# Reordering the second routing: the choice of batch 0 in one run, its scatters ahead of other roots, sums and moments split

**Profile.** The page is one execution under the profiler, slowest core; times in us unless marked ns, Lnnn a source line. Parts: engine busy times, 40 slices in busy tenths (PEclk is TensorE's granted clock), DMA queues, the critical chain, the costliest instruction groups (busy, mean ns, idle before and its releaser), DMA issues. The chain is left out here.

```text
span 572.7 us, 12193 instructions
## 1 busy us (share of the span) xinstructions
PE 485.8 (85%) x3504; PEld 346.6 (61%) x3505; DVE 393.4 (69%) x1306; ACT 241.6 (42%) x492; POOL 324.5 (57%) x372
## 2 busy tenths in 40 slices
PE   5996998999999996898999189899689839989990
PEld 2453544554644633887999135557557628989990
DVE  5987688878888877674446746965878777544464
ACT  1443567766766782433445033210034304344440
POOL 2635368965237568557564587228234675786552
PEclk9996699999999998899999679999889966999996
DMA  6461112244343302445436100000000012432254
GB/s 172 118 177 35 37 57 95 69 119 137 99 128 110 93 15 58 133 113 124 102 103 184 53 1 0 1 0 1 1 0 2 33 43 70 102 92 81 74 165 117
DMA packets 46521, 44.55 MB, mean 78 GB/s; under 512 B 13141, under 2 KB 39952, under 8 KB 46448
## 3 DMA queue, kind: packets, MB, share of 16 engines
q1 hardware_dynamic: 39104, 31.75, 20.4%
q0 software_dynamic: 4544, 9.35, 4.8%
q10 hardware_dynamic: 2816, 2.76, 2.0%
HBM read 30.11 MB, written 15.12 MB: 79 GB/s over the span
## 5 line engine op out<-in xcount | busy, mean ns | idle before, releaser
L1321 ACT ACTIVATE store<-ps 128x512 f32<-128x512 f32 x160 | 91.2, 595 | 58.2 <-PE ps L859 57.9
L1091 DVE TENSOR_REDUCE at_mx<-ps 128x1 f32<-128x512 f32 (+1 forms) x128 | 73.5, 616 | 18.3 <-PE ps L846 18.2
L844 PE MATMUL ps<-at_hats 72*128 72x512 bf16 (+3 forms) x256 | 70.4, 314 | 9.5 <-DVE at_mx L1091 6.4
L474 POOL DMA_INDIRECT expert_rows<-r_rows,r_sloti x64 | 63.0, 984 | 18.8 <-issue 17.8
L1418 POOL TENSOR_SCALAR_AFFINE_SELECT store<-store 128x512 f32<-128x512 f32 x64 | 38.9, 636 | 47.5 <-ACT store L1321 47.4
L859 PE MATMUL ps<-at_hats 74*128 74x512 bf16 (+3 forms) x256 | 63.0, 311 | 0.8 <-ACT store L1321 0.8
L610 POOL DMA_INDIRECT expert_results<-at_vall x39 | 38.9, 997 | 31.9 <-DVE at_vall L552 25.9
L610 POOL DMA_INDIRECT expert_results<-store x39 | 39.5, 1012 | 27.1 <-DVE store L552 16.0
L876 PE MATMUL ps<-store,at_vext 128*32 128x128 f32 (+3 forms) x512 | 49.7, 465 | 2.3 <-ACT at_oT L1278 1.3
L846 PE MATMUL ps<-c_mask_q_bf,c_ident_bf 128*128 128x128 bf16 x256 | 51.5, 226 | 0.0
L844 PEld LDWEIGHTS ps<-at_hats 72*128 72x128 bf16 x256 | 25.8, 101 | 40.2 <-DVE at_mx L1091 23.0
(11 more groups left out here) (341 smaller groups left out, 1029.2 us busy)
## 6 DMA issues: line engine op xcount, KB each, us to landing
at_hats<-parts SPq DMA_DIRECT2D x48, 96.0 KB
at_hats<-parts SPq DMA_DIRECT2D x16, 288.0 KB
moe_w<-moe_w_dram SPq DMA_DIRECT2D x8, 512.0 KB, 4.7
at_vall<-expert_rows SPq DMA_DIRECT2D x39, 64.5 KB
store<-expert_rows SPq DMA_DIRECT2D x39, 64.5 KB
at_hats<-expert_results SPq DMA_DIRECT2D x8, 256.0 KB, 4.0
sm_gates<-expert_results SPq DMA_DIRECT2D x8, 256.0 KB, 3.4
store<-ssm_tables_dram SPq DMA_DIRECT2D x35, 57.0 KB
```

What stands on the lines that cost most here:

```text
L474: pool.indirect_dma_start(self.xs_dram[:, :], bass.IndirectOffsetOnAxis(self.sloti[:, n, k:k + 1], 0), self.rows[:, k, n, :], None).then_i ...
L844: pe.matmul(bankA(n)[:, col:col + (t + 1) * P], hatq[0:MROW, slot, h, t * P:(t + 1) * P], hatk[0:MROW, slot, h, 0:(t + 1) * P], start=True ...
L1091: m = dve.tensor_reduce(mx[:, u % 2, t, h:h + 1], bankA(n)[:, 0:(t + 1) * P], AX.X, ALU.max)
L1321: act.activation(pt[:, u % 2, j // 2, S * (j % 2):S * (j % 2 + 1)], bankB(n), ACT.Exp, scale=1 / math.sqrt(DH)).then_inc(s_e, 1)
```

**Old kernel.**

| what | us |
|---|---|
| time, median of three runs | 578.68 (576.09 to 579.76) |
| profiled execution, its span | 572.7 |
| batch 0: logits read by VectorE | 439.24 |
| batch 0: slots written | 447.82 |
| out of batch 3 done, VectorE adds it | 459.53 |
| GpSimd: idle ahead of the first result scatter at 486.33 | 4.3 |
| granted TensorE clock, 447 to 460 / 460 to 474 / 474 to 490 | 1.00 / 0.59 / 0.72 |
| TensorE busy, 460 to 474 / 474 to 490 / 505 to 552 | 4.50 of 14 / 15.10 of 16 / 46.98 of 47 |

**Computes.**

```python
# third layer, its end
y_gated = (y_proj * gate_values + concept_preserved) / 2.0
x2 = residual + y_gated
xn2 = _ln(x2, norm2_g, norm2_b)
h = jax.nn.gelu(xn2 @ W1.T + b1, approximate=False)
return x2 + h @ W2.T + b2

# fourth layer: 8 experts, the best 2 for each token
logits = jnp.einsum('btd,ed->bte', x, Wr)
probs = jax.nn.softmax(logits / TEMPERATURE, axis=-1)
topk_vals, topk_idx = jax.lax.top_k(probs, TOPK)
router_weights = topk_vals / topk_vals.sum(-1, keepdims=True)
...
h = jax.nn.silu(jnp.einsum('btd,efd->btef', x, W1))
y = jnp.einsum('btef,edf->bted', h, W2)
out = jnp.einsum('bte,bted->btd', gate, y)
```

**Patch.** On VectorE the moments that closed `second_x` and `add` become steps of their own. The choice of batch 0 and its slots follow each other directly, and the add of batch 1, the moments and the last layer normalization come behind them; the moments of batches 2 and 3 stand further behind their adds. GpSimd adds the input as soon as x2 is there, issues the first two scatters of batch 0 ahead of the router's root of batch 1 and the layer normalization's root of batch 3, and the first two of batch 1 ahead of the root of batch 2. TensorE places logits and ranks at other points between the feed-forward layers, and ScalarE takes the transposed rows of batch 1 ahead of `affine2(3)`. Nothing is computed more or less than before.

```diff
--- before.py
+++ after.py
@@ -1989,7 +1989,7 @@
                 for k in range(2):
                     dve.tensor_tensor(ad[:, b % 2, k, :], y, chan[:, k, :], ALU.mult).then_inc(s_ad, 1)
 
-            def second_x(b):
+            def gated_x(b):
                 dve.wait_ge(s_yp, b + 1)
                 dve.wait_ge(s_base, b + 1)
                 if b:
@@ -2000,6 +2000,9 @@
                 dve.tensor_tensor(xi[:, tiles(b), :], xi[:, tiles(b), :], part.rearrange("p (t d) -> p t d", d=D),
                                   ALU.add).then_inc(s_x2, 1)
                 dve.wait_ge(s_x2, b + 1)
+
+            def second_x(b):
+                gated_x(b)
                 ln.moments(dve, xi, b)
 
             normalize(0)
@@ -2055,6 +2058,8 @@
                 dve.wait_ge(s_xs, b + 1)
                 xb = x[:, tiles(b), :]
                 dve.tensor_tensor(xb, bankO.rearrange("p (t d) -> p t d", d=D), xb, ALU.add).then_inc(s_x, 1)
+
+            def moments_of(b):
                 dve.wait_ge(s_x, b + 1)
                 router.moments(dve, b)
 
@@ -2063,23 +2068,26 @@
 
             router.start(dve)
             add(0)
+            moments_of(0)
             ln.normalize(dve, xh2, xi, 2)
             router.normalize(dve, 0)
-            second_x(3)
-            router.read_logits(dve, 0)
-            router.first_choice(dve, 0)
+            gated_x(3)
+            router.choose(dve, 0)
+            router.slots(dve, 0)
+            add(1)
+            moments_of(1)
+            ln.moments(dve, xi, 3)
+            router.normalize(dve, 1)
             ln.normalize(dve, xh2, xi, 3)
-            router.second_choice(dve, 0)
-            add(1)
-            router.slots(dve, 0)
-            router.normalize(dve, 1)
             add(2)
             router.choose(dve, 1)
             router.slots(dve, 1)
+            moments_of(2)
             add(3)
             router.normalize(dve, 2)
             router.plan(dve, 0)
             router.choose(dve, 2)
+            moments_of(3)
             router.slots(dve, 2)
             router.normalize(dve, 3)
             expert(0)
@@ -2193,7 +2201,7 @@
 
             def add_input(b):
                 xb = x[:, tiles(b), :]
-                pool.wait_ge(ln.s_done, TPB * (b + 1))
+                pool.wait_ge(s_x2, b + 1)
                 pool.wait_ge(s_xb, b + 1)
                 pool.tensor_tensor(xb, xb, xi[:, tiles(b), :], ALU.add).then_inc(s_xs, 1)
 
@@ -2204,16 +2212,18 @@
             ln.inverse_root(pool, minus_half, 2)
             router.inverse_root(pool, 0)
             add_input(2)
-            ln.inverse_root(pool, minus_half, 3)
             add_input(3)
             def expert(i):
                 experts.results(pool, i, i % 4)
 
+            router.scatter(pool, 0, 0, range(0, 2))
             router.inverse_root(pool, 1)
-            router.scatter(pool, 0, 0)
+            ln.inverse_root(pool, minus_half, 3)
+            router.scatter(pool, 0, 0, range(2, 4))
             router.scatter(pool, 0, 1)
+            router.scatter(pool, 1, 0, range(0, 2))
             router.inverse_root(pool, 2)
-            router.scatter(pool, 1, 0)
+            router.scatter(pool, 1, 0, range(2, 4))
             router.scatter(pool, 1, 1)
             router.inverse_root(pool, 3)
             router.scatter(pool, 2, 0)
@@ -2300,8 +2310,8 @@
             affine2(2)
             router.copy_rows(act, 0)
             gelu(2)
+            router.copy_T(act, 1)
             affine2(3)
-            router.copy_T(act, 1)
             router.copy_rows(act, 1)
             gelu(3)
             router.copies(act, 2)
@@ -2506,23 +2516,24 @@
             pe.wait_ge(s_x2, 3)
             router.transposes(pe, 0)
             transposed2(2)
-            out(1, first)
-            pe.wait_ge(s_x2, B)
+            out(1, range(0, 1))
+            pe.wait_ge(s_part, B)
             router.logits(pe, 0)
-            out(1, second)
-            hidden(2)
-            transposed2(3)
+            out(1, range(1, 4))
+            hidden(2, first)
             router.ranks(pe, 0)
+            hidden(2, second)
             out(2)
             router.transposes(pe, 1)
-            hidden(3, first)
             router.logits(pe, 1)
-            hidden(3, second)
+            transposed2(3)
+            hidden(3, range(0, 3))
+            router.ranks(pe, 1)
+            hidden(3, range(3, 4))
             out(3, first)
-            router.ranks(pe, 1)
-            out(3, second)
             pe.wait_ge(s_tc2, B)
             router.totals(pe, 0)
+            out(3, second)
             router.transposes(pe, 2)
             router.logits(pe, 2)
             router.ranks(pe, 2)
```

**Estimate beforehand.** The prediction took the first expert transpose on TensorE as the bound, with GpSimd's scatters and later batches' routing ending nearly together before it. Sum: 1.5 us gain not realized, 578.7 + 0.6, about 579.2 us; range 576.0 to 582.5.

**Outcome.** The edit cost 0.92% of the run time.

| | before | after |
|---|---|---|
| time, median of nine runs, us | 576.54 | 581.66 |
| ratio, 95% interval | | 1.0092 [1.0061, 1.0122] |
| span of the profiled execution, us | 572.7 | 577.4 |
| batch 0: slots written | 447.82 | 445.25 |
| batch 3: out product added by VectorE | 459.53 | 464.63 |

The change made the kernel 0.9% slower, 5.3 us by the ratio. The stage before the changed part moves between executions (the same point lies at 411.28 us in one trace and 410.44 in the other), so both traces are read from a common point, VectorE's gated product of batch 0 (the first step of `second_x(0)`), in three stretches: up to the router's transposes of batch 0 on TensorE (435.59 and 436.97), from there to the first expert transpose (474.19 and 478.35), and from there to the end of the span.

The account below looks back on a forecast made before the run.

Parts of the forecast that it names:

- The mechanism that was named: Routing of batch 3 before the first expert tile: later root, rescaling and transposes, 0.6 us paid.
- Scatters were to start 4.5 us earlier: GpSimd's queue: batch 0's slots written near 443.9 instead of 447.8 us, so scatters start 4.5 us earlier.
- Sixteen scatters were to end 1.5 us earlier: GpSimd's queue before the first expert tile: sixteen scatters end near 468.6 us, 1.5 us earlier.
- The two root pairs: GpSimd's queue: two root pairs now stand behind the first scatters, 1.3 us each more.
- The add of batch 3: Batch 3's layer normalization waits for a root behind two scatters: add near 461.1 against 459.53 us, 1.5 to 2 later.
- Batch 3's moments: VectorE: 1.25 us of moments move behind the choice of batch 2; root not before 471.9 us, where it was 470.13.
- The first tile: First expert tile on TensorE: starts near 474.8 us, 0.6 us later, after transposes ending near 474.4.
- a root at 471.9 us: GpSimd's root of batch 3: earliest start 471.9 us; root 1.3 us, rescaling and transposes then end near 474.4.
- the earlier scatters would bring nothing: GpSimd's scatters before the first expert tile: their 1.5 us gain is not realized.
- The slower way that the prediction named: Third routing's delay grows to 4 us through hidden(3), out(3), add(3) at TensorE's lower clock: 583 us; over 1% slower 0.07.

**Why the prediction was right in its direction and too small in its size.**

The prediction was 579.2 us from 578.7, a loss of 0.6 us, with 576.0 to 582.5 as its range. The kernel took 581.66 us against 576.54, nine runs each, ratio 1.0092 [1.0061, 1.0122], which is 5.3 us. That the time lies in the range is in part luck: the kernel before measured 2.1 us faster here than the 578.7 that the sum began with, and 5.3 us on top of 578.7 would have been 584.0, outside it. The mechanism that was named, the routing of later batches coming late behind roots and moments, carried about half of the loss; the sum mis-sized it and left the other part out.

**Main cause.** The change makes the start of the experts wait for the routing of batches 2 and 3. From the router's transposes of batch 0 to the first expert tile the kernel took 38.60 us before and 41.38 after, 2.8 us of the 5.5 that the two traces differ by. Two chains cause this side by side, each enough by itself to move the first tile. With only batch 3's layer normalization late, the kernel before took 41.01 us there and was slower, ratio 1.0076 [1.004, 1.0112]. With only the moments of batches 2 and 3 late and batch 2's root behind two scatters, it took 40.88, though its time can't be told from before (1.0034 [0.9993, 1.0076]). In the changed kernel, putting the layer normalization back alone left 41.55, because the second chain still ended there. Putting back that, the moments of batches 2 and 3, batch 2's root and the input adds gave 38.61, and a time that can't be told from before (1.0016 [0.9972, 1.0061]).

**Second cause, missing from the sum.** GpSimd's input add of batch 0 (an add of 128x512 into x) now starts beside the four rescalings of VectorE's layer normalization of the same batch. The stretch around them, gated product of batch 0 to its router's transposes, took 24.31 us before and 26.53 after. The four rescalings last 1.98 us instead of 1.12, and TensorE idles 4.71 us instead of 3.80, and its transposes and the hidden layer behind them start later and run longer at 1.2 GHz. The edit alone, in the kernel before, gave the same 1.98 and 26.54 us. At least 0.66 of the 2.2 us showed against every trace without the early add. The rest depends on when the clock rises: the seven traces without the early add took 24.2 to 24.5 us in four and 25.9 in three, and the three with it 26.5, so 1.5 us is the mean price in these traces. The Trainium skill (SBUF — State Buffer, Who interferes with whom) says that GpSimd and VectorE share a pair of SBUF ports, that a VectorE `tensor_scalar` in the mode that uses two ports takes it, and that the one that comes second is blocked for the whole instruction. The trace fits this: the rescaling is a `tensor_scalar`, GpSimd's add started at 414.73 us, 0.13 us ahead of it, and the whole growth sits in the first of the four rescalings, which lasted 1.21 us instead of 0.35 and ended 0.09 us behind the add. That it ran in the two-port mode is not shown. The prediction has no term for the moved wait of `add_input`.

**Step by step.** Times here count from the router's transposes of batch 0. Scatters were to start 4.5 us earlier: measured 4.4 us, right. Sixteen scatters were to end 1.5 us earlier: measured zero. The two root pairs put between them were counted; the 1.94 us that GpSimd then waited for batch 1's slots were not. These slots came no earlier than before (22.79 against 22.87 us), since their ranks stand behind three pieces of the hidden layer, which ran slow. Before the change, too, only one root pair stood between the first and the sixteenth scatter and not two; the other was ahead of the first.

The add of batch 3 was to come 1.5 to 2 us later: measured 3.7 us (27.66 us instead of 23.94). This is the term that was most mis-sized. Two copies of ScalarE were exposed (0.73 and 0.87 us of idle TensorE), and then the hidden layer lost the full clock: granted 0.72 from 454 to 460 us where the kernel before had 1.00, six of its matmuls in 4.54 us where eight took 3.84. Batch 3's moments were to move behind the choice of batch 2 and delay the root: right in kind. With batch 3's layer normalization already early again, taking the moments right behind the add again was worth 1.7 us by the traces.

The first tile was to start 0.6 us later: measured 2.8. The sum slipped by itself: from a root at 471.9 us, the durations of the trace before (root 1.3, 1.18 from the start of the rescaling to the start of the transposes, transposes 1.11) lead to 475.5 us and not 474.4, so the prediction's own steps give about 1.3 us. The other 1.5 us are the choice of batch 2, which began 1.84 us later and not 0.3, since the add ahead of it came so late. The transposes in question, before the change:

```profile
472.71 1.11 PE L410 MATMUL ps<-c_ident,r_rows 128*128 128x128 f32 x4 [0.87 <-DVE r_rows L241]
```

That the earlier scatters would bring nothing: right. With the later roots, moments, normalization and input adds put back, the first scatter came 3.4 us earlier than before and the first tile at 38.61 us, as before.

The slower way that the prediction named, a delay of 4 us through the hidden layer at the lower clock for a time of 583 us, was the nearer description of what happened. It was written as the exception.

What stays open: the last 0.5 us, between the first expert tile and the end, was not pursued; over the ten traces of this study that stretch took 98.5 to 99.8 us, so it may be scatter. Most intervals of the single edits are as wide as their effects, so their sizes rest on the stretches of one trace each. They do not always agree: with the input adds, batch 3's layer normalization, batch 3's moments and batch 2's root put back, the two stretches were 3.6 us longer than before while the ratio was 0.9999 [0.9959, 1.0038]. The second stretch repeats well where the code in it is the same (41.38 and 41.40 us with and without the early input adds).

**What to carry to other kernels.**

Before moving a small step ahead on an engine that serves several chains, list which chain each step behind it belongs to: here scatters that began 4.4 us earlier were worth nothing, and the roots and moments that moved back set the end. When putting one suspect back changes nothing, look for a second chain of the same length before acquitting it, and try each suspect alone in the kernel before. An idle engine's work that starts earlier is not free either: check what it will then run beside.

**What the runs showed of the hardware.**

A GpSimd add of 128x512 starting 0.13 us ahead of VectorE's four rescalings of 128x128 made the four last 1.97 or 1.98 us instead of 1.11 or 1.12, in all three traces that had it. The first of the four alone grew, from 0.35 to 1.21 us. The kernel before has the same collision in another place: the router's four rescalings of batch 0, beside the input add of batch 2, last 2.06 us in both kernels, with 1.29 us for the first and 0.34 for the others.

TensorE's clock came back at two distinct times in identical code: the same eight matmuls, started 7.11 or 7.12 us behind the same point, lasted 5.13 to 5.40 us in four traces and 6.75 to 6.77 us in three. That 1.5 us of difference is as large as the effects that the study looked for. In the hidden layer of batch 3, two idle stretches of 0.73 and 0.87 us only 1.5 us apart on TensorE, at full clock until then, were followed by a granted clock of 0.72.
